# Score matmuls that contract over 64 rows instead of 128, with the second exponential order rotated by a pair

**Trace summary.** The page is one execution under the profiler, slowest core; times in us unless marked ns, Lnnn a source line. Parts: engine busy times, 40 slices in busy tenths (PEclk is TensorE's granted clock), DMA queues, the critical chain, the costliest instruction groups (busy, mean ns, idle before and its releaser), DMA issues.

```text
span 162.0 us, 2864 instructions; the slowest of 8 cores (159.3 to 162.1 us)
## 1 busy us (share of the span) xinstructions
PE 145.9 (90%) x892; PEld 101.9 (63%) x892; DVE 122.9 (76%) x469; ACT 112.6 (69%) x232; POOL 78.1 (48%) x113
## 2 busy tenths in 40 slices
PE   7897987999999999998998997999999989999920
PEld 7565755966656765674764554555688757788910
DVE  4866899689898897979659976389479639458881
ACT  3627997587889888897875676684653798864710
POOL 7497999997335223251256924247371550302020
PEclk9999998589999999999999999999999999999985
DMA  5460026520645624234110000000000000000102
GB/s 134 104 201 2 2 67 196 145 83 23 198 96 175 178 48 125 89 65 167 42 26 0 0 4 0 0 0 0 0 4 0 0 0 0 4 2 0 65 4 69
DMA packets 4528, 9.39 MB, mean 58 GB/s; under 512 B 1056, under 2 KB 2464, under 8 KB 4512
## 3 DMA queue, kind: packets, MB, share of 16 engines
q1 hardware_dynamic: 3360, 5.78, 12.7%
q0 software_dynamic: 576, 2.88, 6.1%
q10 hardware_dynamic: 576, 0.52, 1.1%
HBM read 6.82 MB, written 0.52 MB: 45 GB/s over the span
## 4 chain that ended last, share of the span: by engine, by line
PE 55%; DVE 16%; ACT 8%; issue 8%; POOL 5%; DMA 3%; SPq 2%; POOLq 1%; DVEq 0%; ACTq 0%
PE banks L676 12%; PE banks L713 10%; PE banks L692 9%; PE banks L746 7%; PE banks L747 7%; PE banks L576 5%; DVE banks L1251 4%; DMA x_sb<-x 2%; DVE work L1308 2%; PE banks L608 2%; DVE work L1305 2%; SPq L381 2%; POOL rstd L411 1%; DVE qrows_all L1313 1%; DMA alone_all<-kT_flat 1%
## 5 line engine op out<-in xcount | busy, mean ns | idle before, releaser
L1251 DVE CUSTOM_DVE_ANT_0 banks<-banks,later 128x128 f32<-128x128 f32 (+3 forms) x128 | 59.3, 517 | 9.8 <-PE banks L676 9.5
L917 ACT ACTIVATE probs<-banks 128x512 f32<-128x512 f32 (+1 forms) x88 | 45.7, 561 | 8.2 <-PE banks L692 7.9
L676 PE MATMUL banks<-alone_all,qT_all 128*128 128x512 f32 (+1 forms) x88 | 40.0, 460 | 2.4 <-DMA alone_all<-kT_flat 1.1
L521 POOL TENSOR_SCALAR_AFFINE_SELECT probs<-probs 128x512 f32<-128x512 f32 x32 | 20.3, 640 | 37.1 <-ACT probs L917 37.0
L692 PE MATMUL banks<-qT_exp,alone_all 128*128 128x128 f32 (+3 forms) x128 | 35.6, 338 | 0.9 <-issue 0.7
L676 PEld LDWEIGHTS banks<-alone_all,qT_all 128*128 128x128 f32 x88 | 17.4, 199 | 19.5 <-DVE rowmax L1251 11.7
L692 PEld LDWEIGHTS banks<-qT_exp,alone_all 128*128 128x128 f32 x128 | 23.7, 202 | 4.5 <-ACT probs L917 2.0
L713 PE MATMUL banks<-probs,v_sb 128*32 128x128 f32 (+3 forms) x256 | 22.2, 441 | 0.8 <-DVE o_tok L1279 0.4
L1251 DVE DVE_READ_ACCUMULATOR2_ANT rowmax<- 128x1 f32 x128 | 17.8, 139 | 0.0
L411 POOL TENSOR_TENSOR rstd<-veps,neg_half 128x4 f32<-128x4 f32 x6 | 6.5, 1079 | 22.3 <-DVE veps L1175 22.3
L747 PE MATMUL banks<-alone_all,w_hi 128*128 128x512 f32 (+1 forms) x48 | 16.4, 357 | 0.0
(11 more groups left out here) (144 smaller groups left out, 269.6 us busy)
## 6 DMA issues: line engine op xcount, KB each, us to landing
ffn_f<-ffn_w SPq DMA_DIRECT2D x4, 704.0 KB, 4.8
w_hi<-ffn_w POOLq DMA_DIRECT2D x4, 704.0 KB, 4.6
alone_all<-kT_flat SPq DMA_DIRECT2D x28, 64.0 KB, 2.0
out<-x_sb SPq DMA_DIRECT2D x4, 128.0 KB, 2.2
x_sb<-x SPq DMA_DIRECT2D x1, 256.0 KB, 4.0
wqkv<-qkv_w ACTq DMA_DIRECT2D x1, 192.0 KB, 3.3
x_sb<-x ACTq DMA_DIRECT2D x1, 128.0 KB, 2.7
x_sb<-x SPq DMA_DIRECT2D x1, 128.0 KB, 3.3
```

What stands on the lines that cost most here:

```text
L521: nc.gpsimd.affine_select(out=diag, in_=diag, compare_op=ALU.is_ge, fill=0.0, base=0, pattern=[[0, PER], [1, P]], channel_multiplier=-1).t ...
L676: nc.tensor.matmul(banks[:, BANK_S + n % SRING, 0:len(heads) * nk], qT_max[:, u % 2, qt * P:nk], kT[:, u % KRING, heads[0]:heads[-1] + 1, ...
L917: nc.scalar.activation(probs[:, kt, heads[0]:heads[-1] + 1, 0:nq], banks[:, BANK_E + n % ERING, 0:len(heads) * nq].rearrange("p (h n) -> p ...
L1251: last = nc.vector.tensor_tensor_reduce(score, score, later[:, (TILES - 1 - qt) * P:], 1.0, MASKED, ALU.add, ALU.max, rowmax[:, b, qt, hea ...
```

**Old kernel.**

| | before |
|---|---|
| time, median of 3 runs | 164.42 us (163.69 to 164.56) |
| profiled execution | 163.87 us, span 162.0 us on the slowest core |
| PE busy in the span | 145.9 us (90%) |
| DVE busy | 122.9 us (76%) |
| ACT busy | 112.6 us (69%) |
| POOL busy | 78.1 us (48%) |
| mean granted TensorE clock, 8 cores | 0.962 to 0.990 |

**Task.**

```python
def attention(x, qkv_w, qkv_b, proj_w, proj_b):      # x: 16 x 512 x 128, float32
    qkv = x @ qkv_w.T + qkv_b                        # 16 heads of 8
    q, k = rope(q), rope(k)
    scores = einsum('bhid,bhjd->bhij', q, k) * 8 ** -0.5
    scores = where(causal, -inf, scores)
    out = einsum('bhij,bhjd->bhid', softmax(scores), v)
    return out @ proj_w.T + proj_b

x = x + layernorm(attention(layernorm(x)))
x = x + layernorm(ffn(layernorm(x)))                 # 128 -> 2 x 512 (silu gate) -> 512 gelu -> 512 gelu -> 128
```

**Patch.** A score matmul whose heads lie in one pair (0 and 1, or 2 and 3) is given only the 64 rows of that pair of both operands; banks with all four heads keep 128 rows. The rows left out hold zeros in the keys, so the sums are the same. The columns streamed, the banks and the number of instructions are as before. The exponentials take the heads 2, 3 and then 0, 1 within each key tile; the maxima still take 0, 1, 2, 3.

```diff
 MAX_BANKS = [(qt, tuple(range(h, h + n))) for qt, n in ((0, 4), (1, 2), (2, 1), (3, 1)) for h in range(0, PER, n)]
-EXP_BANKS = [(kt, tuple(range(h, h + n))) for kt, n in ((3, 4), (2, 2), (1, 1), (0, 1)) for h in range(0, PER, n)]
+PAIR_ROWS = 2 * ROWS
+
+
+def by_pair(n):
+
+    return [tuple(range(h, h + n)) for h in sorted(range(0, PER, n), key=lambda h: h < PER // 2)]
+
+
+EXP_BANKS = [(kt, heads) for kt, n in ((3, 4), (2, 2), (1, 1), (0, 1)) for heads in by_pair(n)]
...
+            def rows_of(heads):
+
+                if heads[-1] - heads[0] > 1:
+                    return slice(0, P)
+                pair = heads[0] // 2
+                return slice(PAIR_ROWS * pair, PAIR_ROWS * (pair + 1))
...
-                nc.tensor.matmul(banks[:, BANK_S + n % SRING, 0:len(heads) * nk], qT_max[:, u % 2, qt * P:nk],
-                                 kT[:, u % KRING, heads[0]:heads[-1] + 1, 0:nk], start=True, stop=True).then_inc(s_full, 1)
+                r = rows_of(heads)
+                nc.tensor.matmul(banks[:, BANK_S + n % SRING, 0:len(heads) * nk], qT_max[r, u % 2, qt * P:nk],
+                                 kT[r, u % KRING, heads[0]:heads[-1] + 1, 0:nk], start=True, stop=True).then_inc(s_full, 1)
...
-                nq = TOKENS - kt * P
+                nq, r = TOKENS - kt * P, rows_of(heads)
                 for i, head in enumerate(heads):
                     last = nc.tensor.matmul(banks[:, BANK_E + n % ERING, i * nq:(i + 1) * nq],
-                                            kT[:, u % KRING, head, kt * P:(kt + 1) * P],
-                                            qT_exp[:, u % 2, kt * P:TOKENS], start=True, stop=True)
+                                            kT[r, u % KRING, head, kt * P:(kt + 1) * P],
+                                            qT_exp[r, u % 2, kt * P:TOKENS], start=True, stop=True)
...
-                if u and heads[0] == 0:
+                if u and (bank == 0 or EXP_BANKS[bank - 1][0] != kt):
 
                     act.wait_ge(pv_done, TILES * (u - 1) + TILES - kt)
```

**Forecast.** VectorE and ScalarE were taken to bound the attention, with only their idle time able to shrink. Nine shorter waits, 1 to 2 us over 65 us and partly lost again, were taken as a 1.3 us gain: 163.1 us, range 161.0 to 165.6.

**Outcome.** The edit cost 8.3% of the run time.

The changed kernel takes 178.85 us, median of 10 runs (177.33 to 184.40), beside 164.00 us (163.64 to 164.84) for the kernel before. The ratio is 1.083, with a 95% interval of 1.078 to 1.087; it leaves out the executions in which the cores of one die were held back beside the other's, which the median does not. The profiled execution took 175.0 us. The forecast was 163.1 us.

A forecast was written before the change was run, and what follows sets the result against it.

The forecast's parts named there:

- VectorE and ScalarE set the pace, and TensorE only decides how often they run dry: In the attention, from 45 to 60 us, VectorE was busy 13.67 and ScalarE 13.16 of 15 us.
- Scores of opposite pairs stream at once: Maximum and exponential matmuls on opposite row halves overlap in about eight of eleven steps, saving about 0.2 us where both are ready.
- That shortens VectorE's waits by 0.1 to 0.2 us at each of nine: From 40 to 105 us, blocks of value products begin sooner, shortening nine score waits; 1 to 2 us, taken as 1.3.
- The strongest way to the other side: In the attention, half-filled or shortened matmuls hold half clock 5 to 10 us longer, about 167 us; any slowdown over 0.5%: 0.25.
- The tail doesn't change: The tail, like the weight loads and the feed-forward part, was claimed to stay unchanged.

**Why the prediction was wrong.**

The kernel was forecast to gain 1.3 us, to 163.1 us with a range of 161.0 to 165.6 us, and became 8.3% slower by the ratio of 1.083 (the medians are 178.85 and 164.0 us). **The main cause is TensorE's granted clock, which falls to 0.5 (1.2 GHz) in the early attention and stays there:** on core 3 from about 31 to 48 us, and the third of the eight units of attention, which runs there, takes 14.8 us in place of 9.8. The mean clock of the cores went from 0.962 to 0.990 down to 0.896 to 0.946.

- *VectorE and ScalarE set the pace, and TensorE only decides how often they run dry.* Right for the kernel before, and wrong for the changed one between 30 and 50 us: at half clock TensorE is busy 5.00 of 5.00 us and VectorE 2.35 of 5.00.
- *Scores of opposite pairs stream at once.* Right. Two such matmuls start in the same hundredth of a microsecond, where the kernel before had them 0.34 us apart. It was said of about eight of the eleven steps of a unit; by the order of the banks it is seven.
- *That shortens VectorE's waits by 0.1 to 0.2 us at each of nine, and somewhat more over the whole attention, 1.3 us in all.* The step that failed first: the waits did not shrink, they grew from 7.1 to 8.0 us over the five last units at full clock. The sum had a term for the overlap and none for the changes of form around it, of which there are 142 in place of 48. Transposes, warm-up transposes, projections and the banks of four heads stay 128 rows wide, and each change between them and a 64-row matmul empties the array. In the first unit the distance from score to score rose from 0.57 to 0.91 us over two changes, 0.17 us each, and the unit ended 2.9 us later at full clock. In the dense stage overlap and drains nearly cancel: five units at full clock took 1.4 us longer in sum, and so did they with 64 rows from the third unit on alone. A change of form is cheaper where TensorE often waits: 32 two-column matmuls added to the kernel before, with a change before and after each, cost 4.0 us more than the same 32 without one, 0.06 us a change. Even with no fall of the clock there was no gain: with 64 rows from the third unit on alone the kernel took 166.84 us, 1.6% over the one before, and its core 4, whose clock held in the attention in both, took 162.3 us beside 161.4.
- *The strongest way to the other side: half-filled matmuls let the clock fall for some 5 to 10 us more, 167 us.* The mechanism was named rightly; its size and its chance, 0.25 for any slowdown, were far too small, and the sum of 163.1 us had nothing for it. The fall lasted 10 to 31 us on the cores of the profiled execution, where four cores of the kernel before had 3 to 7 us, another came near or behind the last maxima on three cores (0.61 and 0.71 from 105 to 115 us on core 3), and the drains came on top.
- *The tail doesn't change.* Missed: behind the last maxima core 3 lost 3.4 us with the second fall of the clock, and core 0 lost 1.0 us without one.

What lets the clock fall was tried in its two parts, fewer rows at work and changes of form. With 65 rows in the score matmuls, in the full form and so with no change of form that the kernel before didn't have, and with values in all of them, the six executions took 184.41 to 192.31 us, and all eight cores of the profiled one stood at 0.5 for 10 us or more. So fewer rows at work are enough by themselves. With all 128 rows at work and 20 matmuls that change the form added in the first two units, the kernel took 172.23 us and seven cores fell. So the changes of form are enough too, at a dose somewhat above that of the changed kernel; that it is the changes and not the 20 added matmuls is argued from the 32 that cost about 1 us without a change. What both act on is the first two units, where the kernel before is on the edge already: four of its eight cores dipped there too, for 3 to 7 us. With 64 rows in these two units alone the time was 169.45 us, and the clock came back between 35 and 45 us once the full rows did; with 64 rows only after them, 166.84 us. The two losses, 5.2 and 2.6 us, make 7.8 of the 13.6 us that the changed kernel loses by its ratio. The rest fits what the traces show when 64 rows follow 64 rows: seven of eight cores were still at 0.50 from 40 to 45 us. How the fall in the changed kernel itself divides between its drains and its fewer rows was not separated. Half the dose, 65 rows for two of four heads, took 165.46 us, so the loss does not grow in proportion to the rows left out.

The Trainium skill, TensorE: Matmul & The Clock Gate, Part 1, says that a hardware monitor sets the clock by how busy TensorE has been. The busy time that the profile records does not tell it here: in the run with 65 rows and values in all, core 2 was recorded busy 5.00 of every 5.00 us from 30 to 85 us, and its clock stood at 0.50.

**What to carry to other kernels.**

Before TensorE's work is cut to part of its rows, read the granted clock by stretches and core: where it already dips, fewer rows or a few drains can cost far more than the overlap brings, as TensorE then sets the pace. Count the changes of form, not the matmuls: here 142 in place of 48. Matmuls on part of the rows lose when full-width transposes and projections stand between them; whether they gain when they stand together, no run here shows. If such tiling is tried at all, begin it where the stage is dense, where it lost 1.6% in place of 8.3%, and time the first stage apart.

**What the runs showed of the hardware that was not expected.**

- Zeroed rows are not idle rows: the rows left out held only zeros in the keys, and leaving them out, in the full form and with copies in place of the scores of heads 2 and 3, took the kernel from 164.40 to 190.71 us. The loss came with the low clock: at full clock five units took 51.14 us beside 51.09.
- Once at half speed, the clock can stay there although TensorE is never idle. In the run with 65 rows in all score matmuls and zeros in half of them, one core stood at 0.5 from 30 to 85 us with TensorE fully busy all the time; the cores of one execution differed by 18 us, 165.1 to 183.2 us.
- A change of form cost 0.17 us where the array would otherwise be streaming, and 0.06 us on average over 64 changes spread over the attention, where it often waits anyway.
- A row count of 65 keeps the full form and 64 does not: with transposes between them, score matmuls of 65 rows follow each other after 0.56 us, those of 128 rows after 0.57 us and those of 64 rows after 0.91 us.
